# First attention of a transformer block: a second set of slots for TensorE, VectorE and ScalarE in 21 of its 33 turns

### Which function is being tuned?

```python
x = L0_attn_a_x                                  # (2, 2048, 256), 16 heads of 16
x = x + attn_a(layernorm(x), w_in, b_in, w_out, b_out)
x = x + ffn(layernorm(x), W_fc, W_proj)
x = x + attn_b(layernorm(x), Wq, bq, Wk, bk, Wv, bv, temperature)
x = x + ffn(layernorm(x), W_fc, W_proj)

def attn_a(x, ...):
    q, k, v = split(x @ w_in.T + b_in)           # per head
    att = softmax(einsum('blhd,bmhd->blmh', q, k) * scale, axis=2)
    opt = einsum('blmh,blhd->blhd', att, v)      # the softmax's sum, times v of the same row
    return opt @ w_out.T + b_out

def ffn(x, W_fc, W_proj):
    y = square(relu(x @ W_fc.T)) @ W_proj.T
    return (number of spikes of a neuron driven by y in 5 steps) / 5
```

### What does the change do?

The slot numbers become a dictionary. The old numbers (`BESIDE`) stay for turns 0 to 10, for the last turn of the first attention's loop and for the left-over tiles of the second loop; turns 11 to 31 take the new ones (`ALONE`). The keys and values, and the two halves of the queries, can now be copied out of PSUM in slots of their own. No operation is added or taken away.

```diff
-KV_A, Q_A = [13, 14, 15, 16], [18, 20]
-
-UP_A, UP_B = [18, 19, 20, 21, 22, 23, 24, 25], [1, 1, 2, 2, 4, 4, 5, 5]
-
-DOWN_A, DOWN_B = [26, 26, 27, 27, 28, 29, 30, 30], [17, 17, 18, 18, 19, 19, 20, 20]
+BESIDE = dict(turn_opt=9, out=[10, 11], turn_x2=12, kv=[13, 14, 15, 16], q=[18, 20],
+              turn_x1=17, up=[18, 19, 20, 21, 22, 23, 24, 25], down=[26, 26, 27, 27, 28, 29, 30, 30],
+              fac=1, take_opt=7, take_x2=10, take_x1=15, take_k=15, take_v=15,
+              take_q=[20, 20], relu=[19, 23], take_y=29,
+              rec=4, add=11, stats_x1=12, mean_x1=13, stats_x2=6, mean_x2=7)
+ALONE = dict(turn_opt=7, out=[8, 9], turn_x2=10, kv=[12, 13, 15, 15], q=[17, 19],
+             turn_x1=18, up=[19, 21, 21, 21, 23, 23, 24, 24], down=[26, 26, 27, 28, 29, 30, 31, 31],
+             fac=0, take_opt=5, take_x2=9, take_x1=17, take_k=14, take_v=14,
+             take_q=[19, 30], relu=[20, 23], take_y=30,
+             rec=3, add=9, stats_x1=14, mean_x1=15, stats_x2=1, mean_x2=5)
...
+        def plan(it):
+
+            return ALONE if N_STEPS <= it < T else BESIDE
...
-                if c == 15:
+                if c == at["take_k"]:
                     act.wait_ge(qkv_kv, i3 + 1)
                     need(act, qkv_split, 4 * i3)
-
                     a.activation(kvf[:, 0:D], bank_q[:, 0:D], ACT.Copy, scale=temp_sb[:, bass.ds(i3, 1)])
+                if c == at["take_v"]:
                     a.activation(kvf[:, D:2 * D], bank_q[:, D:2 * D], ACT.Copy).then_inc(qkv_kvf, 1)
-                if c == 20:
-                    act.wait_ge(qkv_q, i3 + 1)
-                    need(act, qb_stored[r], 8 * (i3 - r))
-                    for m in range(KC):
+                for m in range(KC):
+                    if c == at["take_q"][m]:
+                        if m == 0:
+                            act.wait_ge(qkv_q, i3 + 1)
+                            need(act, qb_stored[r], 8 * (i3 - r))
                         last = a.activation(attention_q(i3, r)[:, m * P:(m + 1) * P], bank_q[:, m * P:(m + 1) * P],
                                             ACT.Identity, bias=bqb_col[:, m:m + 1])
-                    last.then_inc(qkv_qf, 1)
+                        if m == KC - 1:
+                            last.then_inc(qkv_qf, 1)
```

More of the change, by code:

```diff
@@ L69 @@
 N_PRELUDE_LOADS, N_WEIGHT_LOADS = 5, 8
-KV_A, Q_A = [13, 14, 15, 16], [18, 20]
-UP_A, UP_B = [18, 19, 20, 21, 22, 23, 24, 25], [1, 1, 2, 2, 4, 4, 5, 5]
-DOWN_A, DOWN_B = [26, 26, 27, 27, 28, 29, 30, 30], [17, 17, 18, 18, 19, 19, 20, 20]
+BESIDE = dict(turn_opt=9, out=[10, 11], turn_x2=12, kv=[13, 14, 15, 16], q=[18, 20],
[8 more added lines that the diff above has]
+             rec=3, add=9, stats_x1=14, mean_x1=15, stats_x2=1, mean_x2=5)
+UP_B = [1, 1, 2, 2, 4, 4, 5, 5]
+DOWN_B = [17, 17, 18, 18, 19, 19, 20, 20]
 TURN_B = 24
@@ L761, in head_product, with project_b @@
                         product(i, 0, n)
-            def project_b(i3, c, u=None):
+            def project_b(i3, c, at, u=None):
                 bank_q = qkv_bank(i3)
-                if c == 12:
+                if c == at["turn_x2"]:
                     pe.wait_ge(qkv_xn, i3 + 1)
@@ L774, in project_b @@
                 for n in range(2 * KC):
-                    if c == KV_A[n]:
+                    if c == at["kv"][n]:
                         side, k = divmod(n, KC)
@@ L786, in project_b @@
                 for m in range(KC):
-                    if c == Q_A[m]:
+                    if c == at["q"][m]:
                         if m == 0:
@@ L799, in phase_a @@
                 w, u, g = step_at(it), slice_at(it), group_at(it)
+                at = plan(it)
                 if i is not None:
@@ L825, in phase_a @@
                     if i3 is not None:
-                        project_b(i3, c, u)
+                        project_b(i3, c, at, u)
                     if i1 is not None:
-                        if c == 9:
+                        if c == at["turn_opt"]:
                             pe.wait_ge(att_opt, i1 + 1)
@@ L833, in phase_a @@
                             transpose2(bank_f, opt).then_inc(opt_tr, 1)
[L834 to L841, removed]
+                        for k in range(KC):
+                            if c == at["out"][k]:
+                                if k == 0:
+                                    pe.wait_ge(opt_T, i1 + 1)
+                                mm(bank_f[:, D:2 * D], optT[:, k, :], w_out_sb[:, k, :], start=(k == 0), stop=False)
+                                if k == KC - 1:
+                                    mm(bank_f[:, D:2 * D], ones[:, :], bias[:, D:2 * D], start=False, stop=True).then_inc(oproj, 1)
+                        if c == at["turn_x1"]:
                             ffn_transpose(i1, xn)
                         for f in range(FF // P):
-                            if c == UP_A[f]:
+                            if c == at["up"][f]:
                                 ffn_up(i1, f)
                         for f in range(FF // P):
-                            if c == DOWN_A[f]:
+                            if c == at["down"][f]:
                                 ffn_down(i1, f)
@@ L861, in phase_b @@
                     if left_over(it) is not None:
-                        project_b(left_over(it), c)
+                        project_b(left_over(it), c, BESIDE)
                     if i2 is not None and c == TURN_B:
@@ L1030, in head_maxima, with out_stats @@
                     row_min(i, par, 1)
-            def out_stats(i3, r, c):
-                if c == 6:
+            def out_stats(i3, r, c, at):
+                if c == at["stats_x2"]:
                     dve.wait_ge(ffn_out, i3 + 1)
                     v.bn_stats(st[:, 1, :], xout[:, r, :]).then_inc(qkv_stats, 1)
-                if c == 7:
+                if c == at["mean_x2"]:
                     stand_alone(dve, (qkv_stats, i3 + 1), (qkv_xn, i3))
@@ L1058, in phase_a @@
                             v.tensor_tensor(nrow[:, :], nmax[:, r1, :, 0], nmax[:, r1, :, 1], ALU.min).then_inc(att_min, 1)
-                        if c == 4:
+                        if c == at["rec"]:
                             dve.wait_ge(att_sum, 2 * i1 + 2)
                             v.reciprocal(rec[:, :], tot[:, :]).then_inc(att_rec, 1)
-                        if c == 11:
+                        if c == at["add"]:
                             dve.wait_ge(oproj, i1 + 1)
@@ L1069, in phase_a @@
                             v.tensor_tensor(xin[:, r1, :], bank_f[:, D:2 * D], xa[:, r1, :], ALU.add).then_inc(ffn_x1, 1)
-                        if c == 12:
+                        if c == at["stats_x1"]:
                             ffn_stats_of(i1, r1, ffn_x1, i1 + 1)
-                        if c == 13:
+                        if c == at["mean_x1"]:
                             ffn_mean(i1)
                     if i3 is not None:
-                        out_stats(i3, r3, c)
+                        out_stats(i3, r3, c, at)
                     ahead = next_slice(it)
@@ L1094, in phase_b @@
                     if left_over(it) is not None:
-                        out_stats(left_over(it), 1 - par, c)
+                        out_stats(left_over(it), 1 - par, c, BESIDE)
                         if left_over(it) == T - 2 and c == 8:
@@ L1267, in _, with project_b @@
             act.wait_ge(w_loaded, 16 * N_WEIGHT_LOADS)
-            def project_b(i3, r, c):
+            def project_b(i3, r, c, at):
                 bank_q = qkv_bank(i3)
-                if c == 10:
+                if c == at["take_x2"]:
                     act.wait_ge(qkv_tr, i3 + 1)
@@ L1309, in phase_a @@
                     if i1 is not None:
-                        if c == 1:
+                        if c == at["fac"]:
                             act.wait_ge(att_dlt, i1 + 1)
@@ L1313, in phase_a @@
                             a.activation(fac[:, :, :], dlt[:, :, :], ACT.Exp).then_inc(att_fac, 1)
-                        if c == 7:
+                        if c == at["take_opt"]:
                             act.wait_ge(opt_tr, i1 + 1)
@@ L1317, in phase_a @@
                                 .then_inc(opt_T, 1)
-                        if c == 15:
+                        if c == at["take_x1"]:
                             ffn_columns(i1)
-                        if c == 19:
+                        if c == at["relu"][0]:
                             ffn_act(i1, 0)
-                        if c == 23:
+                        if c == at["relu"][1]:
                             ffn_act(i1, 1)
-                        if c == 29:
+                        if c == at["take_y"]:
                             ffn_take(i1, 1 - par)
                     if i3 is not None:
-                        project_b(i3, 1 - par, c)
+                        project_b(i3, 1 - par, c, at)
             iterations(phase_a)
@@ L1338, in phase_b @@
                     if left_over(it) is not None:
-                        project_b(left_over(it), 1 - par, c)
```

(1 more changed line is left out.)

### What did one profiled run look like?

The page is one execution under the profiler, slowest core; times in us unless marked ns, Lnnn a source line. Parts: engine busy times, 40 slices in busy tenths (PEclk is TensorE's granted clock), DMA queues, the critical chain, the costliest instruction groups (busy, mean ns, idle before and its releaser), DMA issues. The chain is left out here.

```text
span 2752.2 us, 38754 instructions
## 1 busy us (share of the span) xinstructions
PE 2375.9 (86%) x12438; PEld 1036.6 (38%) x12672; DVE 2516.9 (91%) x2602; ACT 2550.5 (93%) x4763; POOL 1277.4 (46%) x1891
## 2 busy tenths in 40 slices
PE   5788888877787787777788999999999999999998
PEld 2244444443443343344342333333333333333334
DVE  4899999999999999999988999999999999999995
ACT  4899999999999999999988999999999999999994
POOL 0146666654455555455442244444434434444444
PEclk8799999999999999999999999999999999999999
DMA  7521212233311111111111111111111101111100
GB/s 211 122 63 50 73 52 69 60 87 82 73 29 35 43 31 34 43 39 33 42 37 50 34 46 43 35 40 44 38 36 45 45 28 47 43 32 43 43 30 16
DMA packets 190929, 140.77 MB, mean 51 GB/s; under 512 B 92163, under 2 KB 177669, under 8 KB 190726
## 3 DMA queue, kind: packets, MB, share of 16 engines
q1 hardware_dynamic: 190406, 137.69, 18.2%
q10 hardware_dynamic: 320, 0.59, 0.1%
HBM read 92.04 MB, written 41.94 MB: 49 GB/s over the span
## 5 line engine op out<-in xcount | busy, mean ns | idle before, releaser
L1050 DVE TENSOR_REDUCE nmax<-score 128x1 f32<-128x1024 f32 x1024 | 1197.7, 1213 | 104.1 <-PE score L815 96.6
L1023 DVE TENSOR_REDUCE nmax<-score 128x1 f32<-128x1024 f32 x1024 | 1210.9, 1218 | 74.3 <-PE score L753 64.6
L1258 ACT ACTIVATE big<-score,nmax 128x1024 f32<-128x1024 f32 x1024 | 1138.3, 1120 | 67.4 <-DVE nmax L1023 56.7
L1301 ACT ACTIVATE score<-score,nmax 128x1024 f32<-128x1024 f32 x1024 | 1119.4, 1099 | 45.9 <-DVE nmax L1050 44.4
L815 PE MATMUL score<-big,shared 128*128 128x512 bf16 x1956 | 627.2, 402 | 264.1 <-ACT score L1301 226.0
L753 PE MATMUL score<-shared 128*128 128x512 bf16 x1906 | 575.1, 385 | 65.5 <-ACT big L1258 32.6
L734 PE MATMUL bank_g<-big,qw 128*32 128x512 f32 x4096 | 544.4, 605 | 1.0 <-ACT qcol L1286 1.0
L753 PEld LDWEIGHTS score<-shared 128*128 128x128 bf16 x2048 | 138.2, 97 | 593.5 <-ACT big L1258 536.3
L815 PEld LDWEIGHTS score<-big,shared 128*128 128x128 bf16 x2048 | 131.0, 98 | 563.8 <-ACT score L1301 470.4
L709 PEld LDWEIGHTS bank_f<-norms,w_fc_sb 128*128 128x128 f32 x2048 | 278.5, 192 | 75.7 <-ACT hid L1219 37.0
L709 PE MATMUL bank_f<-norms,w_fc_sb 128*128 128x128 f32 x2048 | 297.3, 278 | 10.7 <-ACT hid L1219 9.7
(11 more groups left out here) (146 smaller groups left out, 1665.8 us busy)
## 6 DMA issues: line engine op xcount, KB each, us to landing
shared<-q_parts SPq DMA_DIRECT2D x256, 64.0 KB, 2.4
shared<-kb_parts SPq DMA_DIRECT2D x256, 64.0 KB, 2.2
shared<-vb_parts SPq DMA_DIRECT2D x256, 64.0 KB, 2.2
big<-k_parts SPq DMA_DIRECT2D x48, 192.0 KB, 5.3
big<-k_parts SPq DMA_DIRECT2D x24, 256.0 KB, 7.9
kb_parts<-pieces SPq DMA_DIRECT2D x96, 64.0 KB, 1.6
vb_parts<-pieces SPq DMA_DIRECT2D x96, 64.0 KB, 1.6
shared<-in_x SPq DMA_DIRECT2D x32, 128.0 KB, 2.3
```

The costliest lines, as they stand in the source:

```text
L1023: v.tensor_reduce(nmax[:, par, c // NCH, c % NCH:c % NCH + 1], score_b(turn, c)[:, :], AX.X, ALU.max, negate=True).then_inc(max_b, 1)
L1050: v.tensor_reduce(nmax[:, par, c // NCH, c % NCH:c % NCH + 1], score_a(turn, c)[:, :], AX.X, ALU.max, negate=True).then_inc(max_a, 1)
L1258: a.activation(expo[:, c // NCH, (c % NCH) * CH:(c % NCH + 1) * CH], score_b(turn, c)[:, :], ACT.Exp, bias=nmax[:, par, c // NCH, c % NCH: ...
L1301: a.activation(s[:, :], s[:, :], ACT.Exp, bias=nmax[:, par, c // NCH, c % NCH:c % NCH + 1], accum_out=esum[:, par, c // NCH, c % NCH:c % N ...
```

### How fast was the old version?

| what | value |
|---|---|
| median of 3 runs | 2753.06 us |
| the profiled execution, its own time | 2754.12 us |
| span of the profiled execution | 2752.2 us |
| busy over the span: PE, DVE, ACT, POOL | 2375.9, 2516.9, 2550.5, 1277.4 us |
| busy from 900 to 1050 us (a stretch of 150 us in the turns that the change acts on): PE, DVE, ACT, POOL | 115.53, 141.88, 144.62, 73.79 us |
| granted TensorE clock in that stretch | 0.97 |

### Did it help?

Change in run time: -0.8%.

The changed kernel takes 2732.12 us, the median of four runs (2730.81 to 2735.27), against 2753.34 us before (2750.82 to 2753.78, four runs). The ratio is 0.992, with a 95% interval of 0.9907 to 0.9933: about 21 us, or 0.8%, faster. The profiled execution took 2730.81 us and its span is 2729.0 us (2754.12 and 2752.2 before).

The account below looks back on a forecast made before the run. ScalarE and VectorE, driving each other round three score buffers, were taken as the bound. Terms of 7.9, 3.4 and 2 us summed to 13 us, about 12 us saved after waits elsewhere: 2741 us, range 2724 to 2758 us.

Parts of the forecast that it names:

- That the change can only recover waits, of ScalarE and VectorE: Turns 11 to 31: no work removed; only idle time recoverable, ScalarE's 1.12 us and VectorE's 2.2 us a turn, in 21 turns.
- The x2 copy as the surest term: ScalarE's copy of the transposed x2: a whole exponential (1.10 us) more after its transposes, saving 7.9 us.
- The feed-forward evictions: ScalarE's two feed-forward evictions: the second gets a slot more after its matmuls, the first does not; half their idle time, 3.4 us.
- Query split and x1 statistics: Splitting query copies and laying VectorE's x1 statistics beside key and value copies shortens VectorE's stalls: 0.1 us a turn, 2 us.
- ScalarE's listed idle time as the most to be had: All of ScalarE's idle time in the 21 changed turns, 23 us, was the most counted on.
- The heavy slots of TensorE as the way to the other side: Slots 21 and 15: 0.55 us each a turn, costing 23 us, ending at 2763 us; slower by over 0.2%: chance 0.16.

### Why was the prediction right, and what was wrong in its sum?

The kernel became 21 us faster, where 12 us were forecast; the direction and the range held, but not by the sum, in which the largest term was worth nothing and the small ones were too small. That these errors made up for each other was luck. The main cause is the late half of the turn. With only the late slots (from keys and values on) changed the kernel took 2732.68 us, as fast as with all; with only the early slots (output projection and x2) it took 2753.8 us, as before.

The late half has at least three parts. In a turn at full TensorE clock, 40.04 us before and 38.91 after, 0.39 us come from VectorE's x1 statistics, which now fall ahead of the same exponential as ScalarE's key and value copies: with the statistics alone put back the kernel took 2742.53 us. Another 0.27 us come from the feed-forward slots: with these put back too it took 2749.47 us. The largest part, 0.47 us, was left in that kernel, which kept the new slots of keys, values and queries and the early ones; it was not tried alone. With only the late slots a turn took 39.00 us, so beside them the early ones are worth 0.09 us, and most of the 0.47 must lie with keys, values and queries.

- **That the change can only recover waits, of ScalarE and VectorE: right.** No work went, and 20 turns fell from 808.72 to 782.39 us, with VectorE's idle time down by 27.3 us and its busy time the same.
- **The x2 copy as the surest term, 7.9 us: wrong, and the step that failed.** The idle time ahead of the copy was read as time that the kernel would get back. With the early slots alone this wait fell from 7.5 us to 0.0 and the time stayed (ratio 0.9991, interval 0.9981 to 1.0002). ScalarE then waited 4.4 us elsewhere, and VectorE was idle for 44.8 us in 20 turns, against 44.5 before. The wait stood in 8 of the 20 turns, all longer than those at full clock. In seven of them it was of 1.0 us or more, and there TensorE ran at a lower clock for some microseconds (0.57 of full speed from 1000.8 to 1004.8 us): the steps ahead of the transposes took 1.06 us and not 0.59.
- **The feed-forward evictions, 3.4 us, and that the first gets no more time: too small, and wrong.** The first gets a slot more as well: its last up step stays in slot 21, and the eviction goes from 19 to 20. Both lost their wait (idle time 6.4 us before, 0.0 after). The exponentials ahead of the two had taken 1.52 and 1.28 us from start to start, and now take 1.11 and 1.09: 0.60 us a turn, 12 us in 20. Not all of that is due to the feed-forward slots. With them and the statistics put back these exponentials took 1.27 us each, and the turn was 0.27 us longer than with the statistics alone put back (39.57 against 39.30 us), 5 us in 20.
- **Query split and x1 statistics, 0.1 us a turn, 2 us: mis-sized.** The statistics alone are 0.39 us a turn. With both query copies in one slot a turn at full clock took 0.09 us more, about 2 us in 21 turns, but the step into the second attention 4.9 us less; which of the two kernels is faster stays open.
- **ScalarE's listed idle time as the most to be had, 23 us: wrong.** 26.3 us were had in 20 turns, and in a turn at full clock 1.13 us, where 0.83 us of idle time had been listed. Part of a wait hides in the tail of an exponential, the read of its accumulator (0.19 us at 925.96). In the kernel before one exponential starts at 924.95 us and the next at 926.40: 0.36 us over 1.09, of which the trace lists 0.25. Over a turn the starts give 1.85 us over 1.09 a slot. After the change 0.50 us of that are left, and the split query copies cost 0.2 us. The Trainium skill, on the page "Perfetto Trace Analysis" under "Optimizing Scalar/DVE Operations", says that a profiled instruction shows about twice its overhead for reaching data, since the half in which the write is acknowledged overlaps with the next instruction. In the overlap this trace agrees: an exponential of 1.09 us and a read of 0.19 take 1.09 us together from start to start. That it is a half, no run here shows.
- **The heavy slots of TensorE as the way to the other side: right that it would not come.** The three up steps in slot 21 took 1.50 us, and TensorE had caught up two scores later, with no wait of VectorE listed; nor is one listed behind slot 15. The one stall left (0.50 us in the turn shown) is behind slots 18 and 19.
- **Left out: the way into the second attention.** The second query copy in slot 30 makes its store late, and TensorE waits 6.7 us for the load behind it, against 2.0 before. With the copy in slot 20 in turn 31 alone the wait was 1.2 us and the kernel took 2727.45 us. So the sum is 27.6 us gained in 21 turns (26.3 in 20), less 4.7 us there, 22.9 us in all. Between two marks that stand in the same slot of both kernels, the small exponential `fac` of turns 10 and 32, 892.7 us became 870.4, or 22.3 us less; the medians differ by 21.2.

### What carries over to other kernels?

Where two engines of nearly equal load pass buffers in a ring, a wait of one can be worth nothing while the other still has to catch up (here 7.5 us of it were); look for the place where the waiting changes sides, and lay the extra steps of both ahead of the same item. Add up starts, and not idle time: a wait that hides in an instruction's tail counts as busy. Sort turns by the granted clock before two of them are compared. And moving a copy later in a steady loop delays its store; look at what loads it where the loop ends.

### What did the runs show of the hardware that was not expected?

TensorE's granted clock fell in some turns, always in, or just behind, the stretch of a turn in which it makes only scores. Windows of the kernel before (busy times of PE, weight loads, DVE, ACT, POOL, then the granted clock):

```profile
1029.10:1040.90 11.80, 6.24 (x22) 1.39 (x22) 11.80 (x15) 11.55 (x23) 2.88 (x8) 1.00 0.31 78
1040.90:1045.60 4.70, 4.07 (x13) 1.93 (x12) 4.28 (x4) 4.52 (x9) 3.79 (x5) 0.64 0.00 0
```

TensorE had been busy for 6.24 of 11.80 us at 2.4 GHz; then the mean clock was 0.64 of full speed for 4.7 us, so most of them ran at 1.2 GHz. A turn with such a fall took up to 40.88 us and not 40.04; in the changed kernel, up to 39.64 us and not 38.91. How many turns are hit differs from kernel to kernel with the same loop: over 20 turns the excess above the turn at full clock was 4.2 us with the change and 8.1 us with the queries of turn 31 moved, although turns 11 to 30 are the same in both. So one profile can differ from another of nearly the same kernel by some microseconds for this alone, and the length of 20 turns weighs less than that of a turn at full clock. What decides which turn is hit was not tried.
